# A wait for one exponential ahead of each record scatter

**Profile.** The page is one execution under the profiler, slowest core; times in us unless marked ns, Lnnn a source line. Parts: engine busy times, 40 slices in busy tenths (PEclk is TensorE's granted clock), DMA queues, the critical chain, the costliest instruction groups (busy, mean ns, idle before and its releaser), DMA issues.

```text
span 602.0 us, 8580 instructions
## 1 busy us (share of the span) xinstructions
PE 415.3 (69%) x2892; PEld 192.6 (32%) x2892; DVE 351.7 (58%) x1131; ACT 380.7 (63%) x515; POOL 385.3 (64%) x415
## 2 busy tenths in 40 slices
PE   3798899898998998998997965264056566666000
PEld 2223233333333332332332313153045355454000
DVE  6532768688686796787773755854023434433085
ACT  2699999999999999989999961023022222221046
POOL 6300003777777777777777777777618888888655
PEclk9799999999999999999999995566555857676555
DMA  3699991101010000000000000000055656533597
GB/s 105 180 239 304 227 240 45 57 23 27 11 26 7 7 22 8 2 23 6 3 22 3 3 20 2 19 2 2 1 158 87 115 83 94 65 35 35 76 303 210
DMA packets 83123, 43.64 MB, mean 73 GB/s; under 512 B 13319, under 2 KB 82707, under 8 KB 83072
## 3 DMA queue, kind: packets, MB, share of 16 engines
q1 hardware_dynamic: 61568, 36.18, 23.4%
q0 software_dynamic: 21504, 6.81, 9.8%
HBM read 21.27 MB, written 44.40 MB: 109 GB/s over the span
## 4 chain that ended last, share of the span: by engine, by line
PE 33%; ACT 26%; POOL 13%; DVE 13%; issue 11%; DMA 4%; SPq 0%; ACTq 0%; DVEq 0%
ACT large L911 16%; POOL records L513 10%; PE PV L686 9%; PE S L670 6%; PE M L823 4%; PE S L808 3%; POOL sums L531 3%; ACT OT L896 2%; PE M L588 2%; PE PV L696 2%; ACT LR L889 2%; PE M L617 1%; PE PV L817 1%; PE M L611 1%; DMA sums<-centred,target 1%
## 5 line engine op out<-in xcount | busy, mean ns | idle before, releaser
L513 POOL DMA_INDIRECT records<-rec,index x256 | 254.8, 995 | 153.6 <-DVE index L1324 75.5
L911 ACT ACTIVATE large<-S,shift_now 128x1024 f32<-128x1024 f32 x256 | 274.7, 1122 | 17.3 <-PE S L670 16.2
L686 PE MATMUL PV<-large,V 128*9 128x512 f32 x1024 | 135.6, 602 | 0.2 <-ACT large L911 0.2
L531 POOL DMA_INDIRECT sums<-centred,target x64 | 99.2, 1549 | 34.8 <-DVE centred L1492 19.2
L670 PE MATMUL S<-LR 64*128 64x512 bf16 x512 | 100.6, 391 | 19.9 <-ACT large L911 17.5
L670 PEld LDWEIGHTS S<-LR 64*128 64x128 bf16 x512 | 24.7, 93 | 160.0 <-ACT large L911 117.1
L986 ACT ACTIVATE X<-S 128x256 f32<-128x256 f32 x16 | 6.1, 383 | 78.4 <-PE S L808 78.4
L1181 DVE COPY LR<-M 128x1024 bf16<-128x1024 bf16 x42 | 28.7, 683 | 19.3 <-PE M L588 19.3
L823 PE MATMUL M<-large,AK 128*128 128x256 f32 x64 | 28.2, 587 | 9.6 <-DVE AK L1472 9.6
L817 PE MATMUL PV<-ident,AK 128*128 128x128 f32 x32 | 8.4, 354 | 32.7 <-DVE AK L1465 32.7
L799 PE MATMUL S<-ident,X 128*128 128x128 f32 x64 | 15.3, 386 | 22.7 <-DMA X<-records 22.7
(11 more groups left out here) (187 smaller groups left out, 700.1 us busy)
## 6 DMA issues: line engine op xcount, KB each, us to landing
records<-blank SPq DMA_DIRECT2D x1, 6176.0 KB, 29.9
X<-records SPq DMA_DIRECT2D x16, 386.0 KB, 3.6
large<-sums SPq DMA_DIRECT2D x24, 256.0 KB, 4.1
sums<-blank SPq DMA_DIRECT2D x2, 2112.0 KB
large<-L_ffn_w_dram SPq DMA_DIRECT2D x2, 2048.0 KB, 18.6
records<-rec,index POOLq DMA_INDIRECT x256, 2.1
X<-L_attn_x_dram SPq DMA_DIRECT2D x8, 256.0 KB, 2.6
sums<-Z SPq DMA_DIRECT2D x8, 256.0 KB
```

The lines of the kernel that those rows point to most:

```text
L513: pool.indirect_dma_start(records, bass.IndirectOffsetOnAxis(ap=index[:, i * TOP + k:i * TOP + k + 1], axis=0), rec[:, i, :], None, bounds ...
L531: pool.indirect_dma_start(sums[n % SUMS], bass.IndirectOffsetOnAxis(ap=target[:, u, i:i + 1], axis=0), ye[:, u, i, :], None, bounds_check= ...
L686: mm = pe.matmul(PV[g % 2][32 * i:32 * i + VCOLS, :], V[:, 2 * c + k, QUAD * g + i, :], E[:, u % 2, i, k, :], start=c == 0 and k == 0, sto ...
L911: nc.scalar.activation(E[:, u % 2, 2 * (i // 2):2 * (i // 2) + 2, i % 2, :], S[:, 2 * (n % 2):2 * (n % 2) + 2, :], ACT.Exp, bias=shift_now ...
```

**Timings so far.**

| what | value |
|---|---|
| time, median of 3 runs | 601.83 us (601.8 to 603.18) |
| the profiled execution's own time, its span | 603.7 us, 602.0 us |
| granted TensorE clock, mean | 0.834 |
| busy: TensorE, ScalarE, VectorE, GpSimd | 415.3, 380.7, 351.7, 385.3 us |
| record scatters (L513) | x256, 254.8 us busy, mean 995 ns, first at 98.9 us, last at 433.3 us |
| exponentials (L911) | x256, 274.7 us busy, mean 1122 ns, first at 20.9 us, last at 354.7 us |
| index (L1324) | x8, first at 97.8 us, last at 386.3 us |
| additions into HBM (L531) | x64, 99.2 us busy, mean 1549 ns |

**Task.**

```python
def _L0_attn_ref(x):
    xh = x.reshape(B, T, H, hd)
    x_centered = xh - jnp.mean(xh, axis=1, keepdims=True)
    corr = jax.nn.softmax(jnp.einsum('bthd,bThd->bhtT', x_centered, x_centered), axis=-1)
    return jnp.einsum('bhtT,bThd->bthd', corr, xh).reshape(B, T, D)

def _moe_forward(...):                       # E = 64, K = 8, CAP = 128
    topk_idx, topk_w = _route(x, gate_weight, e_bias)
    flat_e = topk_idx.reshape(-1)
    order = jnp.argsort(flat_e)
    sorted_e = flat_e[order]
    pos = jnp.arange(Sk) - offsets[sorted_e]
    xe = jnp.zeros((E, CAP, H), x.dtype).at[sorted_e, pos].set(x[order // K], mode='drop')
    h = silu(jnp.einsum('ech,efh->ecf', xe, w1)) * jnp.einsum('ech,efh->ecf', xe, w3)
    ye = jnp.einsum('ecf,ehf->ech', h, w2)
    ...                                      # weighted, summed over each token's experts
    return out + shared

x = _layernorm(x + _L0_attn_ref(x), axis=-1)
x = _layernorm(x + _L0_ffn_ref(x, ...), axis=-1)
```

**Change tried.** Ahead of its other wait, each scatter waits until `exp_done` has reached a count. For scatter n (0 to 31) of batch p the count is that of the exponential 22 + n of batch p + 1, which runs on into batch p + 2 from n = 11 on; it is capped at 256, the number of all exponentials, and a wait for a count that the scatter before it has already waited for is left out.

```diff
 AHEAD = 3
+
+FIRST_AT = 22
 
@@
+        def exps_for(p, n):
+
+            return min((p + 1) * CHUNKS + FIRST_AT + n, BATCHES * CHUNKS)
+
@@
                 for i in range(TILES):
                     for k in range(TOP):
                         n = i * TOP + k
+                        if exps_for(p, n) > exps_for(p, n - 1):
+                            wait(pool, exp_done, exps_for(p, n))
                         landed = scattered[p % 2][n % AHEAD]
                         wait(pool, landed, scatters_before(p, n % AHEAD) + 16 * (n // AHEAD))
                         pool.indirect_dma_start(
```

**Forecast.** The prediction took GpSimd's 256 back-to-back scatters to set the end where the change acts; no added wait binds, so 203 x 0.00 = 0 us. It forecast no change: 602.0 us, between 599.8 and 606.0.

**After the run.** New time over old: 1.0073, so slower.

The median went from 601.83 to 606.6 us, of 19 runs each (599.78 to 603.99 before, 602.98 to 608.82 after); the ratio is 1.0073, with a 95% interval of 1.0056 to 1.009, or 3.4 to 5.4 us.

A forecast was written before the change was run, and what follows sets the result against it.

The forecast's parts named there:

- That no exponential would come too late for the scatter that waits for it: Ahead of each scatter: added waits are met early, by 9 us at the first scatter and the seventh batch's eleventh.
- That the added waits move nothing else and cost 203 x 0.00 us, since a satisfied wait is free: Ahead of scatters: 203 waits added, nothing else moved; gap 0.30 us with or without a wait, so 0 us.
- The way to the other side that was named: Between GpSimd's scatters: stepping over each second wait costs 0.04 us, 8 us in all, about 609 us; chance of slower 0.16.
- That GpSimd's scatters set the end, and that a delay of theirs is hardly given back: GpSimd issues 256 scatters back to back, last landing at 435.4 us, then experts' records load; later delays are hardly given back.

**Why the prediction of no change was wrong.**

**That no exponential would come too late for the scatter that waits for it: right.** In the trace after the change every scatter starts at least 8.96 us after the end of the exponential that it waits for. With the exponentials counted 32 earlier, so that each was over at least 51.6 us before, the kernel took 606.86 us, as long as the change.

**That the added waits move nothing else and cost 203 x 0.00 us, since a satisfied wait is free: this step failed.** The price was read from gaps: 0.30 us ahead of a scatter with no wait, with one, and ahead of an addition into HBM with two. Those are instructions whose landing, where they wait for one, had come early. They show nothing of what happens when it comes late, and that is where the cost is: the added waits moved the landing wait, and the sum had no term for that. A scatter carries at most one wait on itself in these traces. Before, that was the landing wait; with a second wait, the one named first, for the exponential, took its place on 196 of the 256 scatters, and where these also wait for a landing, that wait moved to an instruction of its own ahead. When a landing comes late, so that GpSimd stands still for it, a scatter that carries the wait starts 0.27 us after the landing; one that stands behind a separate wait starts 0.75 us after it.

**The main cause, and its size.** The change took the wait for the landing off the scatter; that made each late landing dearer by 0.49 us and made more landings count as late. Three scatters are in flight at 1.28 us each, so a landing is waited for 3.83 us after its scatter's start. By these figures it must have come within 3.83 - 0.27 = 3.56 us before the change and within 3.83 - 0.75 = 3.08 us after it. The places where GpSimd stood still over 0.35 us between two scatters, waits for the index aside, went from 5 to 12, and the time lost there from 1.3 to 8.5 us; 1.2 us of the 8.5 follow no late landing (below).

An estimate from the 11 late landings of that trace, each place taken 0.49 us shorter or at nothing: with the landing wait on the scatter they would have cost 2.6 us instead of 7.3, so that 4.7 us are due to the place of the wait. (Late landings differ from one execution to the next: the trace of the kernel before lost 1.3 us to them, that with the two waits exchanged 2.1.) Of the 7.2 us that the places grew by, 1.5 had been lost before to waits for the index, which are gone. The rest, 5.7 us, is what the scatters took longer from first to last (340.05 against 334.31 us), and since the experts' loads wait for the last landing, it reached the end, less the 1.7 us by which that execution had started its scatters earlier: the span went from 602.0 to 605.7 us.

This is shown by exchanging two statements: with the landing wait named first, and both waits and all counts kept, the kernel took 601.62 us (ratio to the kernel before 0.999, 95% interval 0.9976 to 1.0004), scatters started 0.266 us after a late landing, and from first to last they took 334.44 us. With four scatters in flight in place of three, so that a landing has 1.28 us longer, the change took 601.95 us and the kernel before 602.03 us: with another period of room the place of the wait no longer matters.

The Trainium skill bears on this in "Perfetto Trace Analysis", section "DMA Instruction — SWDGE (GPSIMD)": an instruction that waits is pushed into a wait queue, and the sequencer is free for the next one, while by its section "Sequencer-only Instruction (DRAIN, etc)" a wait there holds the sequencer before it can fetch what follows. The trace agrees in direction, with 0.27 against 0.75 us; the page has no times for the two. The same page says in "Identifying Dependency Chains" that further wait conditions may stand on an inserted EventSemaphore instruction; here 193 such instructions came with 203 waits.

**The way to the other side that was named: right in direction, wrong in kind.** It had some 0.04 us for each of 203 waits, 609 us in all; no row shows that price, and gaps that are printed to 0.01 us would not hide it. There is no such toll: with the waits exchanged, all 203 together cost nothing that can be measured, and the ordinary gap stays 0.30 us. The cost is 0.3 to 1.5 us in a dozen places.

**That GpSimd's scatters set the end, and that a delay of theirs is hardly given back: right in the main.** Of the 7.2 us, 5.7 reached the last scatter; the 1.5 us of waits for the index took up the rest.

**What stays open.** One of the 12 places, 1.2 us beyond the usual gap at 250.64 us, follows no late landing: the landing had come 3.06 us before. With the exponentials counted 32 earlier there are two such places among 16, 3.06 and 3.10 us after the landing, and the first is at the same scatter, the 18th of the fourth batch. In all three the separate wait for the landing itself ran late, 2.85 to 2.89 us after that landing; what held GpSimd there the traces do not tell.

**What to carry to other kernels.**

Where an instruction has several waits, find out which of them it carries itself, and let that be the one that comes last; waits that are long met go on the instructions ahead. These runs show it for indirect DMAs of GpSimd, where the wait that the program names first is the one carried. A wait is not free because the steady gap is unchanged: look at the places where the other wait comes late. And take a releaser named in a profile for a guess when several semaphores are waited for: set its end beside the start of the wait first.

**What the runs showed of the hardware.**

Late landings go together with packets on a queue that the profile calls an instruction queue. After the change GpSimd stood still over 0.35 us ahead of 12 scatters, and 11 of these places begin 0.2 to 1.3 us after the end of such a packet (queue q8). Of all 256 landings in that trace, the 15 that took over 3.08 us each have a packet of q8 at some time between the scatter's start and the landing; of the other 241, 41 do. Here is the traffic of one place, 276 to 280 us, in which the scatter at 278.99 us was held up (queue, kind: packets, MB, share of 16 engines):

```profile
q0 software_dynamic: 144, 0.00, 2.2%
q8 instruction: 1, 0.02, 1.5%
```

Beside the scatters' own packets, one instruction packet of 0.02 MB is all that moved, and the landing that this scatter waited for took 3.34 us in place of 2.1. That the packet causes the delay is argued from the times, not tested.

The Trainium skill, "Runtime: NRT & Kernel Launch", section "Instruction fetch mechanics", says that instructions are refilled in 16 KiB blocks over a DMA queue and calls the cost mostly hidden. The profile here has 29 packets of 0.48 MB in all on q8, which agrees in size; whether the cost is hidden from the scatters no run here tested, and the times above speak against it.
